# Diagonal products in two half steps, warm-up products in ten groups of three, and new instruction orders

## The edit

The `diag` step of a tile is cut into two steps, each with half of the 16 head groups (64 of the 128 products); the waits stand in the first and the signal in the second. The warm-up products go from 25 in three listed sizes, of which the list issues two groups (12 and 9), to ten groups of 3, all issued, some of them behind the weight sums. The Tanh activation `warm`, first in ScalarE's list before, gets a buffer of its own and a place late in the list. All four lists are ordered anew; the diff shows the parts of them that are spoken of.

```diff
-KEEP = (12, 9, 4)
+KEEP = (3,) * 10
 ORDER = {
     "tensor": parsed("""
-        keep.0 keep.1 wsum.0.0 wsum.0.1 T.0.0 T.0.1 wsum.1.0 wsum.1.1 gate.0 gate.1 gate.2 wsum.2.0 up.0.0
-        gate.3 gate.4 up.0.1 up.0.2 up.0.3 up.0.4 T.1.0 T.1.1 up.0.5 down.0.0 down.0.1 down.0.2 up.1.0 wnorm.0.0
+        keep.0 keep.1 wsum.0.0 keep.2 keep.3 keep.4 wsum.0.1 keep.5 keep.6 keep.7 T.0.0 T.0.1 wsum.1.0 wsum.1.1
+        keep.8 keep.9 gate.0 gate.1 wsum.2.0 gate.2 gate.3 gate.4 up.0.0 up.0.1 up.0.2 T.1.0 T.1.1 up.0.3 up.0.4
...
-        xt.2 bg.1 diag.0 xt.3 yoff.1 yst.1 tds.1 turn.0 bg.2 skipx.1 diag.1 yoff.2 yst.2 out.0 bg.3 tds.2
-        skipx.2 diag.2 turn.1 out.1 z.3.3 yst.3 yoff.3 skipx.3 turn.2 diag.3 out.2 T.4.0 turn.3 T.4.1 out.3
+        xt.1 ds.2.0 bg.0 skipx.0 yst.0 z.3.2 yoff.0 xt.2 diag.0.0 bg.1 tds.0 diag.0.1 xt.3 yoff.1 yst.1 tds.1
+        bg.2 turn.0 skipx.1 diag.1.0 diag.1.1 yoff.2 out.0 yst.2 turn.1 tds.2 skipx.2 diag.2.0 bg.3 diag.2.1
+        out.1 z.3.3 skipx.3 yst.3 yoff.3 turn.2 diag.3.0 diag.3.1 out.2 T.4.0 turn.3 T.4.1 out.3 up.4.0 up.4.1
...
     "vector": parsed("""
-        stats.F.0 aggr.F.0 thr.0 mark.0.0 quant.0.0 mark.0.1 quant.0.1 quant.0.2 quant.0.3 quant.0.4 thr.1
-        xlo.0.0 xlo.0.1 mark.1.0 stats.F.1 quant.0.5 quant.1.0 mark.1.1 aggr.F.1 quant.1.1 quant.1.2 hid.0.0
+        stats.F.0 aggr.F.0 thr.0 mark.0.0 quant.0.0 mark.0.1 quant.0.1 quant.0.2 quant.0.3 xlo.0.0 xlo.0.1 thr.1
+        mark.1.0 stats.F.1 aggr.F.1 quant.0.4 quant.0.5 quant.1.0 mark.1.1 thr.2 quant.1.1 quant.1.2 quant.1.3
...
     "scalar": parsed("""
-        warm abs.0.0 abs.0.1 apply.F.0 abs.1.0 abs.1.1 xhi.0.0 xhi.0.1 abs.2.0 sig.0.0 sig.0.1 sig.0.2 hhi.0.0
+        abs.0.0 abs.0.1 apply.F.0 abs.1.0 xhi.0.0 xhi.0.1 abs.1.1 abs.2.0 sig.0.0 sig.0.1 sig.0.2 sig.0.3
...
-        decays.7 c.3.5 decays.8 decays.9 seg.2.0 decays.10 decays.11 B.2.0 decays.12 decays.13 silu.3.0 silu.3.1
-        silu.3.2 silu.3.3 silu.3.4 silu.3.5 z.3.1 z.3.0 decays.14 decays.15 decays.16 decays.17 decays.18
-        decays.19 btok.0 xb.0 z.3.2 btok.1 xb.1 btok.2 sqr.0 gt.0 w3last xb.2 sqr.1 btok.3 gt.1 xb.3 z.3.3 gt.2
+        decays.7 c.3.4 decays.8 decays.9 decays.10 decays.11 decays.12 decays.13 c.3.5 decays.14 decays.15
+        decays.16 decays.17 seg.2.0 decays.18 decays.19 silu.2.4 silu.3.0 silu.3.1 silu.3.2 silu.3.3 B.2.0
+        silu.3.4 z.3.0 warm silu.3.5 xb.0 btok.0 z.3.2 btok.1 xb.1 sqr.0 btok.2 z.3.1 gt.0 xb.2 sqr.1 gt.1
...
+        warmed = sb("warmed", [P, 1])
...
-        def pe_tile_diag(pe, t):
-
-            pe.wait_ge(m_r, t + 1)
-            pe.wait_ge(xb_r, t + 1)
-            for h in range(HQ):
+        def pe_tile_diag(pe, t, part):
+
+            if part == 0:
+                pe.wait_ge(m_r, t + 1)
+                pe.wait_ge(xb_r, t + 1)
+            for h in range(part * HQ // 2, (part + 1) * HQ // 2):
...
-            ins.then_inc(yin_r, 1)
+            if part == 1:
+                ins.then_inc(yin_r, 1)
...
-                nc.scalar.activation(ms[0][:], ones[:, 0:1], ACT.Tanh)
+                nc.scalar.activation(warmed[:], ones[:, 0:1], ACT.Tanh)
```

More of the change, by code:

```diff
@@ L90 @@
     "tensor": parsed("""
-        keep.0 keep.1 wsum.0.0 wsum.0.1 T.0.0 T.0.1 wsum.1.0 wsum.1.1 gate.0 gate.1 gate.2 wsum.2.0 up.0.0
-        gate.3 gate.4 up.0.1 up.0.2 up.0.3 up.0.4 T.1.0 T.1.1 up.0.5 down.0.0 down.0.1 down.0.2 up.1.0 wnorm.0.0
-        up.1.1 down.0.3 up.1.2 down.0.4 down.0.5 up.1.3 T.2.0 T.2.1 up.1.4 down.1.0 down.1.1 down.1.2 up.1.5
-        up.2.0 T.3.0 down.1.3 up.2.1 t.0.0 down.1.4 t.0.1 down.1.5 T.3.1 up.2.2 dt.0.0 c.0.0 c.0.1 up.2.3 up.2.4
-        c.0.2 c.0.3 up.2.5 up.3.0 down.2.0 c.0.4 down.2.1 down.2.2 t.1.0 down.2.3 up.3.1 up.3.2 down.2.4 t.1.1
@@ L96 @@
[L96 to L100, removed]
@@ L101 @@
-        z.3.1 xt.0 ds.2.0 decays.16 decays.17 bg.0 decays.18 decays.19 yst.0 skipx.0 xt.1 yoff.0 tds.0 z.3.2
-        xt.2 bg.1 diag.0 xt.3 yoff.1 yst.1 tds.1 turn.0 bg.2 skipx.1 diag.1 yoff.2 yst.2 out.0 bg.3 tds.2
-        skipx.2 diag.2 turn.1 out.1 z.3.3 yst.3 yoff.3 skipx.3 turn.2 diag.3 out.2 T.4.0 turn.3 T.4.1 out.3
-        up.4.0 up.4.1 tt.0 up.4.2 up.4.3 down.4.0 tt.1 up.4.4 up.4.5 down.4.1 down.4.2 up.5.0 up.5.1 down.4.3
-        up.5.2 down.4.4 up.5.3 up.5.4 down.4.5 down.5.0 down.5.1 up.5.5 down.5.2 down.5.3 down.5.4 down.5.5
+        keep.0 keep.1 wsum.0.0 keep.2 keep.3 keep.4 wsum.0.1 keep.5 keep.6 keep.7 T.0.0 T.0.1 wsum.1.0 wsum.1.1
@@ new lines @@
+        keep.8 keep.9 gate.0 gate.1 wsum.2.0 gate.2 gate.3 gate.4 up.0.0 up.0.1 up.0.2 T.1.0 T.1.1 up.0.3 up.0.4
+        up.0.5 wnorm.0.0 down.0.0 down.0.1 down.0.2 T.2.0 T.2.1 up.1.0 up.1.1 down.0.3 down.0.4 down.0.5 up.1.2
+        up.1.3 down.1.0 down.1.1 up.1.4 up.1.5 down.1.2 t.0.0 T.3.0 up.2.0 t.0.1 up.2.1 T.3.1 down.1.3 down.1.4
+        down.1.5 dt.0.0 c.0.0 c.0.1 up.2.2 up.2.3 c.0.2 c.0.3 up.2.4 up.2.5 down.2.0 c.0.4 down.2.1 down.2.2
+        down.2.3 up.3.0 up.3.1 t.1.0 t.1.1 down.2.4 down.2.5 seg.0.0 up.3.2 dt.1.0 up.3.3 X.0.0 X.0.1 up.3.4
@@ new lines @@
+        X.0.2 X.0.3 up.3.5 c.1.0 c.1.1 down.3.0 down.3.1 down.3.2 c.1.2 down.3.3 down.3.4 down.3.5 c.1.3 B.0.0
+        c.1.4 t.2.0 t.2.1 ds.0.0 t.3.0 t.3.1 dt.2.0 seg.1.0 B.1.0 X.1.0 dt.3.0 X.1.1 X.1.2 X.1.3 c.2.0 c.2.1
+        ct.2.0 c.2.2 c.2.3 ds.1.0 c.2.4 c.3.0 decays.0 decays.1 c.3.3 c.3.4 c.3.2 c.3.1 decays.2 decays.3 c.3.5
+        decays.4 decays.5 decays.6 decays.7 decays.8 decays.9 decays.10 decays.11 decays.12 decays.13 decays.14
+        decays.15 seg.2.0 decays.16 decays.17 decays.18 decays.19 X.2.0 X.2.1 z.3.0 X.2.2 X.2.3 B.2.0 z.3.1 xt.0
@@ new lines @@
+        xt.1 ds.2.0 bg.0 skipx.0 yst.0 z.3.2 yoff.0 xt.2 diag.0.0 bg.1 tds.0 diag.0.1 xt.3 yoff.1 yst.1 tds.1
+        bg.2 turn.0 skipx.1 diag.1.0 diag.1.1 yoff.2 out.0 yst.2 turn.1 tds.2 skipx.2 diag.2.0 bg.3 diag.2.1
+        out.1 z.3.3 skipx.3 yst.3 yoff.3 turn.2 diag.3.0 diag.3.1 out.2 T.4.0 turn.3 T.4.1 out.3 up.4.0 up.4.1
+        up.4.2 up.4.3 tt.0 tt.1 down.4.0 up.4.4 up.4.5 down.4.1 down.4.2 up.5.0 up.5.1 down.4.3 up.5.2 up.5.3
+        down.4.4 up.5.4 down.4.5 down.5.0 down.5.1 up.5.5 down.5.2 down.5.3 down.5.4 down.5.5
@@ L106 @@
     """),
     "vector": parsed("""
-        stats.F.0 aggr.F.0 thr.0 mark.0.0 quant.0.0 mark.0.1 quant.0.1 quant.0.2 quant.0.3 quant.0.4 thr.1
-        xlo.0.0 xlo.0.1 mark.1.0 stats.F.1 quant.0.5 quant.1.0 mark.1.1 aggr.F.1 quant.1.1 quant.1.2 hid.0.0
-        thr.2 quant.1.3 quant.1.4 mark.2.0 quant.2.0 hid.0.1 hid.0.2 mark.2.1 quant.1.5 stats.F.2 hid.0.3
-        hid.0.4 aggr.F.2 stats.F.3 hid.0.5 quant.2.1 hid.1.0 winorm hid.1.1 aggr.F.3 hid.1.2 setup res.0
-        stats.M.0 aggr.M.0 hid.1.3 hid.1.4 hid.1.5 wilo.0 wilo.1 hid.2.0 res.1 stats.M.1 aggr.M.1 hid.2.1
@@ L113 @@
[L113 to L127, removed]
@@ L128 @@
-        ms.3 aggr.F.5 xlo.4.1 fin.3 stats.F.6 aggr.F.6 hid.4.0 hid.4.1 hid.4.2 hid.4.3 xlo.5.0 xlo.5.1 hid.4.4
-        hid.4.5 hid.5.0 hid.5.1 hid.5.2 hid.5.3 hid.5.4 res.4 hid.5.5 res.5
+        stats.F.0 aggr.F.0 thr.0 mark.0.0 quant.0.0 mark.0.1 quant.0.1 quant.0.2 quant.0.3 xlo.0.0 xlo.0.1 thr.1
+        mark.1.0 stats.F.1 aggr.F.1 quant.0.4 quant.0.5 quant.1.0 mark.1.1 thr.2 quant.1.1 quant.1.2 quant.1.3
+        hid.0.0 hid.0.1 stats.F.2 hid.0.2 aggr.F.2 quant.1.4 quant.1.5 mark.2.0 quant.2.0 stats.F.3 aggr.F.3
@@ new lines @@
+        winorm hid.0.3 hid.0.4 hid.0.5 mark.2.1 quant.2.1 hid.1.0 hid.1.1 res.0 stats.M.0 aggr.M.0 hid.1.2 setup
+        hid.1.3 wilo.0 hid.1.4 hid.1.5 wilo.1 hid.2.0 hid.2.1 res.1 stats.M.1 aggr.M.1 conv.0.0.1 conv.0.0.2
+        conv.0.1.1 conv.0.0.3 conv.0.1.2 conv.0.1.3 hid.2.2 hid.2.3 dts.0.8 dts.0.9 dts.0.10 conv.0.2.1
+        conv.0.2.2 conv.0.2.3 conv.0.3.1 conv.0.3.2 hid.2.4 dts.0.11 hid.2.5 conv.0.4.1 dts.0.12 conv.0.4.2
+        conv.0.4.3 conv.0.3.3 dts.0.13 dts.0.15 dts.0.16 hid.3.0 hid.3.1 res.2 stats.M.2 aggr.M.2 hid.3.2 w.0
@@ new lines @@
+        xwl.0.0 hid.3.3 xwl.0.1 xwl.0.2 xwl.0.3 dts.1.8 dts.1.9 hid.3.4 dts.1.10 dts.1.11 conv.1.0.1 conv.1.0.2
+        conv.1.0.3 conv.1.1.1 hid.3.5 conv.1.1.2 dts.1.12 conv.1.1.3 conv.1.2.1 conv.1.2.2 dts.1.13 conv.1.2.3
+        res.3 stats.M.3 aggr.M.3 conv.1.3.1 dts.1.15 dts.1.16 conv.1.3.2 conv.1.4.1 conv.1.3.3 conv.1.4.2
+        conv.1.4.3 state.0 xnlo.3.0 xnlo.3.1 w.1 xwl.1.2 xwl.1.0 dts.3.0 dts.3.1 xwl.1.1 conv.2.0.1 xwl.1.3
+        conv.2.0.2 conv.2.1.1 conv.2.0.3 conv.2.1.2 dts.3.8 conv.2.1.3 dts.3.9 dts.3.10 dts.3.11 dts.3.12
@@ new lines @@
+        conv.2.2.1 dts.3.13 dts.3.14 dts.3.15 dts.3.16 dts.3.17 conv.2.2.2 conv.2.3.1 conv.2.2.3 conv.2.3.2
+        conv.2.3.3 conv.2.4.1 state.1 stack.1 conv.2.4.2 conv.2.4.3 conv.3.0.1 conv.3.1.1 dts.2.8 dts.2.9
+        conv.3.0.2 conv.3.2.1 dts.2.10 dts.2.11 conv.3.0.3 dts.2.12 dts.2.13 conv.3.2.2 conv.3.4.1 conv.3.2.3
+        dts.2.15 conv.3.1.2 dts.2.16 conv.3.3.1 conv.3.3.2 conv.3.5.1 conv.3.5.2 conv.3.4.2 conv.3.3.3
```

(40 more changed lines are left out.)

## The program it belongs to

```python
x = x + 0.5 * ffn(layernorm(x))            # ternary weights: clip(round(w / mean|w|), -1, 1)
x = x + mamba(layernorm(x))
x = x + 0.5 * ffn(layernorm(x))
# x: (2, 2048, 256) f32; ffn hidden 704: (sigmoid(x @ q(w1).T) * (x @ q(w2).T)) @ q(w3).T
# mamba: proj = x @ W_in * mup -> z, xBC, dt; xBC = silu(causal conv of 4 taps)
#   64 heads of 8, state 128:
#   state = state * exp(-dt * exp(A_log)) + (dt * x) B;  y = state C + D x
#   out = rmsnorm(y * silu(z)) * norm_w @ W_out
```

## Where the time went without the edit

| | us |
|---|---|
| median of 3 runs | 227.81 (227.51 to 228.01) |
| profiled execution, its own time | 227.5 |
| its span on the slowest core (core 0) | 225.9 |
| the other cores' spans | 221.7 to 225.3 |
| PE busy | 201.7 (89%) |
| ACT busy | 174.8 (77%) |
| DVE busy | 163.0 (72%) |
| POOL busy | 142.5 (63%) |
| granted TensorE clock, mean of core 0 | 0.985 |

### One profiled run, no edit

The page is one execution under the profiler, slowest core; times in us unless marked ns, Lnnn a source line. Parts: engine busy times, 40 slices in busy tenths (PEclk is TensorE's granted clock), DMA queues, the critical chain, the costliest instruction groups (busy, mean ns, idle before and its releaser), DMA issues.

```text
span 225.9 us, 6100 instructions; the slowest of 8 cores (221.7 to 225.9 us)
## 1 busy us (share of the span) xinstructions
PE 201.7 (89%) x1889; PEld 128.1 (57%) x1889; DVE 163.0 (72%) x335; ACT 174.8 (77%) x379; POOL 142.5 (63%) x204
## 2 busy tenths in 40 slices
PE   5449969999999999999799997889999798989994
PEld 3343446666654756556385443664675457568772
DVE  0387896594988888799959999994568486754441
ACT  2484776999998997898979999998788844754650
POOL 6485698887898847879848101224598867416550
PEclk9999988999999999999999999999999889999999
DMA  4999620000000000000000000000000000000002
GB/s 119 260 306 322 151 5 3 0 0 3 1 4 0 0 1 3 0 6 0 0 3 0 1 1 3 0 0 3 3 3 4 3 3 3 3 0 4 1 3 93
DMA packets 9487, 7.46 MB, mean 33 GB/s; under 512 B 4784, under 2 KB 8560, under 8 KB 9456
## 3 DMA queue, kind: packets, MB, share of 16 engines
q1 hardware_dynamic: 9456, 7.07, 11.6%
HBM read 6.55 MB, written 0.52 MB: 31 GB/s over the span
## 4 chain that ended last, share of the span: by engine, by line
PE 61%; ACT 12%; issue 10%; DVE 7%; POOL 6%; DMA 2%; ACTq 0%; DVEq 0%; POOLq 0%
PE bank L572 14%; PE bank L607 9%; PE bank L772 5%; PE bank L1213 4%; PE bank L1250 3%; PE bank L530 3%; PE bank L749 3%; DMA x<-x_in 2%; PE bank L763 2%; PE bank L1190 2%; PE bank L546 2%; PE bank L1180 2%; PE bank L1227 2%; DVE xc L1044 2%; PE bank L818 2%
## 5 line engine op out<-in xcount | busy, mean ns | idle before, releaser
L1044 DVE SCALAR_TENSOR_TENSOR xc_light<-bank,cw,xc_light 128x509 f32<-128x509 f32 x45 | 32.3, 741 | 2.3 <-ACT xc_light L860 1.2
L723 POOL TENSOR_TENSOR shared<-shared 128x512 f16<-128x512 f32 (+1 forms) x24 | 28.7, 1211 | 7.1 <-ACT shared L717 7.1
L772 PE MATMUL bank<-xnT,wi 128*128 128x512 f16 x126 | 29.7, 379 | 1.1 <-ACT lB L877 0.5
L572 PE MATMUL bank<-shared,w12T 128*128 128x512 f16 x132 | 30.6, 379 | 0.0
L607 PE MATMUL bank<-w3T,shared 128*128 128x256 f16 (+1 forms) x192 | 25.1, 283 | 0.0
L607 PEld LDWEIGHTS bank<-w3T,shared 128*128 128x128 f16 (+1 forms) x192 | 19.1, 101 | 5.8 <-issue 1.0
L1268 ACT ACTIVATE XB<-xdt 32x128 f32<-32x128 f32 x64 | 19.6, 307 | 1.9 <-PE bank L1213 1.2
L572 PEld LDWEIGHTS bank<-shared,w12T 128*128 128x128 f16 x132 | 12.8, 98 | 13.6 <-issue 0.2
L772 PEld LDWEIGHTS bank<-xnT,wi 128*128 128x128 f16 x126 | 11.6, 97 | 15.4 <-issue 4.0
L708 DVE SCALAR_TENSOR_TENSOR shared<-shared,bank 128x512 f32<-128x512 f32 (+1 forms) x19 | 12.6, 681 | 9.4 <-POOL shared L723 5.8
L717 ACT ACTIVATE shared<-shared 128x512 f16<-128x512 f32 (+1 forms) x24 | 14.3, 627 | 2.2 <-DVE shared L708 2.2
(11 more groups left out here) (204 smaller groups left out, 511.3 us busy)
## 6 DMA issues: line engine op xcount, KB each, us to landing
x<-x_in SPq DMA_DIRECT2D x4, 512.0 KB, 12.6
xc<-W_in_in SPq DMA_DIRECT2D x1, 1344.0 KB, 14.2
M<-w1T_in SPq DMA_DIRECT2D x2, 352.0 KB, 6.6
dec<-w2T_in SPq DMA_DIRECT2D x2, 352.0 KB, 8.3
xu<-w3T_in SPq DMA_DIRECT2D x1, 640.0 KB, 9.6
wo<-W_out_in SPq DMA_DIRECT2D x1, 512.0 KB, 5.2
out<-x SPq DMA_DIRECT2D x2, 256.0 KB, 2.2
zs<-mup_in SPq DMA_DIRECT2D x1, 256.0 KB, 11.8
```

The costliest lines, as they stand in the source:

```text
L572: ins = nc.tensor.matmul(dst[0:n, :], w12T[:, k, col:col + n], xsplit[f][j][:, k, 0:pass_tokens(f)], start=(k == 0 and j == 0), stop=(k == ...
L723: nc.gpsimd.tensor_tensor(low, src, high, ALU.subtract).then_inc(hlo_ready, 1)
L772: ins = nc.tensor.matmul(dst[:], wi16[jw][:, k, col:col + P], xnT[:, jx, k, :], start=(i == 0), stop=(i == len(PRODUCTS) - 1))
L1044: ins = nc.vector.scalar_tensor_tensor(out=dst[:, EDGE:], in0=src[:, EDGE - shift:UNIT - shift], scalar=cw[:, n, tap:tap + 1], in1=dst[:, ...
```

## Expected

The prediction took TensorE to bound most of the span, with other engines and TensorE's clock state setting the ends. Its terms, -1.0 + 0.7 - 0.5 - 1.2 = -2.0 us, gave 225.8 us, range 223.3 to 228.5.

## Measured

The kernel now needs 3.5% more time.

| | before | after |
|---|---|---|
| median of all runs, us | 227.91 (227.51 to 228.35, 4 runs) | 236.88 (234.21 to 237.87, 4 runs) |
| median without the slowed run, us | 227.91 (4 runs) | 236.05 (234.21 to 237.71, 3 runs) |
| ratio | | 1.035 (95% interval 1.026 to 1.045) |
| profiled execution, its own time | 227.5 | 236.05 |
| its span on the slowest core | 225.9 (core 0) | 234.5 (core 4) |

What follows compares the result with a forecast made beforehand.

Steps and rivals of the forecast that it cites:

- TensorE bounds most of the span.: Whole span: TensorE busy for 89%, the chain of waits through it for 61%; other engines and its clock at the ends.
- The gate products at full pace, 1.0 us gained.: Start: more warm-up products bring twelve gate products from 0.41 to 0.24 us each, 2.0 us off; VectorE gives half back.
- The late table load, 0.7 us lost.: Start: without early `warm`, the first table load (1.28 us) falls behind the wait for weights; 0.7 us counted on the path.
- The two table loads saved, 0.5 us gained.: ScalarE's list: decay exponentials ahead of last silu and z steps remove loads at 155.34 and 166.70 us, 2.56 us; 0.5 counted.
- The tile loop, 1.2 us gained.: Tile loop: split `diag` and new order may close a 1.45 us gap or make another; 1.2 us counted with all reordering.
- The strongest case the other way: Table load costs its whole 1.28 us, gates stay at half pace, tile loop gains nothing: 229.1 us; slower had chance 0.23.

## Review

### Why the prediction was wrong

The main cause, shown: in the new order, two of the four block masks that GpSimd makes run beside steps of VectorE that they block, in a stretch (112 to 159 us) where VectorE's list sets the time. A block mask is a fill and two long selects. With the selects cut to an eighth, the changed kernel took 231.5 instead of 236.1 us, while the kernel before stayed at 227.5. With the lists of before put back from 111 us on as well, it took 228.2. So of about 8 us, 4.5 are the masks and 3.3 the order behind 111 us; what is left is the start, under 1 us and within the intervals. (The parts were timed beside a kernel before of 227.5 us, the whole beside one of 227.9, so they add up to a little more.) Neither the divided diag products nor the warm-up products are the main loss: both are still in the kernel of 228.2 us.

Point by point:

- **"TensorE bounds most of the span."** This is the step that failed. For the whole span it reads so (89% busy), but not in the stretch that decides. In the kernel before, VectorE's slices on the page are 9s from 119 to 152 us; in the two windows of 12 us from 124 to 148 us it is busy for 11.8 and 11.5 us, TensorE for 11.4 and 8.8. Moving one projection on TensorE so that the decay products began 3.9 us earlier moved the first step of the tile loop by 1.0 us only. The sum had no term for VectorE or GpSimd in that stretch, which means it put them at nothing without a reason; there the masks cost 4.5 us and the order 3.3. Even its worst case, 229.1 us, lies 7 us under the measured 236.1.
- **The gate products at full pace, 1.0 us gained.** Half held. Twelve take 2.75 us instead of 4.89, as said, but the first gates begin at 19.14 instead of 17.25 us. Nine warm-up products (2.1 us) now stand between the two sums of the first weight, and the sums themselves come later. The last of the twenty gate products does end 1.0 us earlier (24.6 to 23.6 us, medians of the cores), but the gain does not last: at the end of the front's residual sums (105 us) the kernel is 0.6 us behind, not ahead.
- **The late table load, 0.7 us lost.** Right in kind: it waits for the weights, from 7.97 to 9.25 us. What it costs was not measured alone.
- **The two table loads saved, 0.5 us gained.** Wrong in sign. The loads went, but to save them the last silus must wait for all decays. With this move alone in the kernel before, the time rose from 227.6 to 229.7 us. Saving 2.56 us of loads pushed the last silu back by 4.6 us. "TensorE is busy there throughout" says that there is work, not that the work is what others wait for.
- **The tile loop, 1.2 us gained.** Less than half of it: from its first step to the last residual sum it is 62.5 us before and 62.0 after, and with the small selects it is 61.9 before and 62.5 after, so even 0.5 us is not certain. The gap of 1.45 us went, and others of 1.38 and 1.73 us stand inside the diag products.
- **The strongest case the other way** (table load, gates, loop) named three places, none of which holds the loss.

What the blocking looks like: a copy of 0.19 us that meets a select of GpSimd takes 1.20 us: it ends 0.05 us after the select does, as a wait would, not a slower copy. The Trainium skill, page "SBUF — State Buffer", section "Who interferes with whom", states that VectorE and GpSimd share a pair of ports as an exclusive lock, held for a whole instruction, and that a VectorE step contends if it is a copy in a two-port mode, or if it has two inputs in SBUF and the GpSimd instruction reads SBUF. The traces agree, by three rows (the mode of the copies is in no row). The copies took up to 1.20 us; the dt steps with two on-chip inputs took 0.98 and 1.31 us instead of 0.43 and 0.41. The convolution steps, which read one input from a bank, kept their 0.70 to 0.74 us beside the selects at 134.5 to 137.2 us (4.21 us for six).

By the same section of that page of the Trainium skill the fills of the masks should be harmless to steps with two inputs; in the kernel before, a dt step ran mostly beside a fill (117.74 to 118.17 us, the fill from 117.83 to 118.78) and took 0.43 us, which agrees.

One more cost is visible but small. On four of eight cores the products behind TensorE's wait of 3.0 us ran slow (2.72 us for six, granted clock 0.86 from 136 to 148 us on core 4), and on the other four at full pace (1.46). The masks' part and this one are not independent: with the small selects the wait was shorter, and the slow stretch was gone.

Where the time went can be followed in VectorE's list, from the last convolution step of the second stretch ahead to the last of all (core 4, worked out from the traces). That took 39.0 us before and 47.1 after, and with the small selects 39.0 and 42.3. The masks' part is 4.7 us there: 3.6 are the blocked steps, and 0.9 are two waits for ScalarE that are gone with the small selects. The order's part is 3.4 us. Of it, 0.9 are a step of 0.48 us (the weights of the state) that now takes 1.38, beside a GpSimd product of 1.08 us; 0.6 are a longer wait ahead of that step, for ScalarE's exponential; 0.5 are one more step ahead of the last convolution step. The other 1.4 us are spread and not located. ScalarE's order may hide behind this: the decays ahead of the silus cost 2 us in the kernel before, but in the kernel with small selects the tile loop starts no later after VectorE's last convolution step than before (8.3 against 8.4 us).

What stays open: those 1.4 us, and whether the order can be mended cheaply. Putting the state's exponential ahead of the dt products of the next stretch gave 234.9 us in the changed kernel, 1.1 us less, partly because the step of 1.38 us no longer met GpSimd; but the intervals overlap, and its trace shows 1.4 us at the start of the tile loop and nothing at the last residual sum. Moving the masks earlier in GpSimd's list made the changed kernel slower, 239.6 us, as they met other VectorE steps and held back GpSimd's own work. No run shows a place for all four masks in the new order where they cost nothing.

### What to carry to other kernels

Read the bound from the stretch in which the change moves things, for every engine, and compare how far each engine's list has come at the same step; here the engine with the longest idle wait was the one that was ahead. When lists are reordered, look at which GpSimd instructions stand beside VectorE copies and two-input steps: long, unhurried work such as building masks was free in one place and cost up to 1 us per meeting in another. Saving table loads made the kernel slower here, because the steps that needed the switch are the ones that others wait for.
